# Two more TensorE products behind each unit of the dense part, in the first layer of a two-layer GNN

**Profile.** The page is one execution under the profiler, slowest core; times in us unless marked ns, Lnnn a source line. Parts: engine busy times, 40 slices in busy tenths (PEclk is TensorE's granted clock), DMA queues, the critical chain, the costliest instruction groups (busy, mean ns, idle before and its releaser), DMA issues.

```text
span 3235.6 us, 59003 instructions
## 1 busy us (share of the span) xinstructions
PE 2130.5 (66%) x12737; PEld 1823.3 (56%) x12738; DVE 1613.0 (50%) x5775; ACT 788.2 (24%) x2328; POOL 2390.4 (74%) x2533
## 2 busy tenths in 40 slices
PE   1477888898896666666745767677776644444444
PEld 0466677777786666666643446456654634434433
DVE  6567654466443343433436766766677333333233
ACT  3511122212221111111103544444444100000000
POOL 6777777777777777777747777777777777777776
PEclk9777667756776666656657879888898655555555
DMA  6333456644563433434322224245543422222222
GB/s 182 104 109 105 113 148 169 166 131 131 160 165 104 118 103 104 113 104 110 105 65 54 53 61 126 77 117 133 133 116 85 128 64 75 70 70 76 64 75 61
DMA packets 458587, 343.60 MB, mean 106 GB/s; under 512 B 134845, under 2 KB 415241, under 8 KB 458261
## 3 DMA queue, kind: packets, MB, share of 16 engines
q0 software_dynamic: 79616, 163.02, 19.2%
q1 hardware_dynamic: 313803, 143.57, 16.7%
q10 hardware_dynamic: 64842, 33.67, 3.6%
HBM read 314.38 MB, written 25.67 MB: 105 GB/s over the span
## 4 chain that ended last, share of the span: by engine, by line
POOL 30%; PE 29%; issue 20%; DVE 10%; DVEq 6%; DMA 3%; ACT 1%; POOLq 0%; ACTq 0%
POOL ring L602 29%; PE bank L1491 12%; PE bank L1598 7%; PE bank L1579 7%; DVEq L1375 2%; DVE work L1307 1%; DVE agg L1035 1%; DMA ring<-h_table,idx 1%; DVE SS L1027 1%; DVE work L1305 1%; DMA ring<-g_table,idx 1%; DVE win_a L1323 1%; DVE agg L1314 1%; PE bank L1523 1%; ACT agg L825 1%
## 5 line engine op out<-in xcount | busy, mean ns | idle before, releaser
L602 POOL DMA_INDIRECT ring<-g_table,idx x1244 | 1177.8, 947 | 406.8 <-issue 370.6
L602 POOL DMA_INDIRECT ring<-h_table,idx x1204 | 1143.4, 950 | 394.0 <-issue 349.4
L1491 PE MATMUL bank<-SS,ring 128*128 128x80 f32 x4976 | 988.5, 351 | 608.6 <-DMA ring<-g_table,idx 397.2
L1491 PEld LDWEIGHTS bank<-SS,ring 128*128 128x128 f32 x4976 | 938.5, 265 | 728.7 <-issue 548.4
L1035 DVE TENSOR_TENSOR agg<-agg,bank 128x80 f32 (+1 forms) x933 | 191.9, 234 | 1084.3 <-PE bank L1491 1048.8
L1579 PE MATMUL bank<-work,agg 128*128 128x490 bf16 x984 | 306.7, 438 | 189.1 <-DVE work L1305 111.3
L825 ACT ACTIVATE agg<-agg 128x128 bf16<-128x128 bf16 x984 | 314.6, 390 | 339.9 <-DVE agg L1314 280.8
L1323 DVE TENSOR_TENSOR win_a<-win_a,bank 128x490 f32 x544 | 359.5, 661 | 71.5 <-PE bank L1579 68.4
L1027 DVE TENSOR_SCALAR SS<-bank,dst_tab,w_tab 128x80 f32<-128x80 f32 x1248 | 363.8, 353 | 17.3 <-DVE work L1138 10.9
L725 ACT ACTIVATE es<-ef 128x256 f32<-128x256 f32 x390 | 160.6, 412 | 774.9 <-DVE agg L1035 715.0
L1491 PE MATMUL bank<-SS,es 128*66 128x80 f32 x2488 | 328.9, 292 | 5.3 <-ACT es L727 5.3
(11 more groups left out here) (203 smaller groups left out, 1363.7 us busy)
## 6 DMA issues: line engine op xcount, KB each, us to landing
ef<-in_edge_attr SPq DMA_DIRECT2D x390, 128.0 KB
work<-h_table SPq DMA_DIRECT2D x114, 320.0 KB
work<-g_table SPq DMA_DIRECT2D x114, 320.0 KB, 4.3
ring<-g_table,idx POOLq DMA_INDIRECT x1244
ring<-h_table,idx POOLq DMA_INDIRECT x1204
x_table<-work ACTq DMA_DIRECT2D x14, 448.0 KB, 3.3
g_table<-work ACTq DMA_DIRECT2D x14, 448.0 KB, 3.0
work<-x_table ACTq DMA_DIRECT2D x14, 448.0 KB
```

Source lines behind the costliest of these rows:

```text
L602: pool.indirect_dma_start(ring[0:rows, u, k * D:(k + 1) * D], None, table[:, :], bass.IndirectOffsetOnAxis(ap=idx[0:rows, par, u, k:k + 1] ...
L1491: last = mm(to, left, tiles[0:rows, k, :], start=(k == 0), stop=(k == K - 1))
```

**Starting point.**

| | before |
|---|---|
| median of 3 runs | 3234.88 us (3234.51 to 3235.98) |
| the profiled execution | 3237.48 us, span 3235.6 us |
| PE busy | 2130.5 us (66%) |
| DVE busy | 1613.0 us (50%) |
| ACT busy | 788.2 us (24%) |
| POOL busy | 2390.4 us (74%) |
| granted clock, mean | 0.697 |
| chain that ended last | POOL 30%, PE 29%, issue 20%, DVE 10% |
| L602 gathers | x2448, 947 and 950 ns |
| L1579 first layer, product of a unit | x328, mean 555 ns |
| L1598, products of apply, both layers | x2352, 281 ns |

**Computes.**

```python
h = jnp.maximum(_layernorm(x), 0.0)
# layer 0
eh = edge_feat @ weight_edge                       # 64 -> 128
agg = segment_sum(eh + h[src], dst, num_nodes)
deg = segment_sum(ones, dst, num_nodes)
x = x + relu((agg * clip(deg, 1)**-0.5) @ weight + bias)
h = jnp.maximum(_layernorm(x), 0.0)
# layer 1: GCN with self loops, norm = dinv[row] * w * dinv[col]
x = x + relu(segment_sum((h @ W)[row] * norm, col, n) + b)
```

**Modification.** Behind each unit of the first layer, `BUSY` = 2 products of the constant `iota_h` with itself, 128 x 128 by 128 x 490, go into bank 5, which nothing reads in this stage. The small window of the edge sums, which lay in bank 5, moves to bank 6, where `fl` lies too; so the first `apply` of a flush waits for the last edge sum to be added.

```diff
@@ -70,6 +70,7 @@
     WD = 5
+    BUSY = 2
     NW = NB * WD
@@ -213,7 +214,7 @@
         hb = [bank[3], bank[4]]
         fl = bank[6][:, 0:DW]
-        ewin = bank[5][0:DX, 0:EW]
+        ewin = bank[6][0:DX, 256:256 + EW]
         degs = bank[6][:, 0:2 * G].rearrange("p (g j) -> p g j", j=2)
@@ -1579,6 +1580,9 @@
                         last = mm(hb[par][:, 0:NW], left[:, h, n, :], vb[par][h],
                                   start=(h == 0 and n == 0), stop=(h == tiles - 1 and n == parts - 1))
                 last.then_inc(L.hot_done, 1)
+                if L is L0:
+                    for _ in range(BUSY):
+                        mm(bank[5][:, 0:NW], iota_h[:, 0:P], iota_h[:, 0:NW], start=True, stop=True)
@@ -1593,6 +1597,8 @@
                 if t == 0:
                     pe.wait_ge(L.hot_added, f * UB + (UA + UB + 2))
                     pe.wait_ge(L.flushed, f + 1)
+                    if L is L0:
+                        pe.wait_ge(edge_added, f * HE + (JA * HE + HE + 1))
                 pe.wait_ge(L.block_in[t % GS], f * (16 * FS // GS) + 16 * (t // GS + 1))
```

**After the run.** The kernel needs nearly the same time, 0.47% less.

The kernel with the change takes 3219.24 us (median of 5 runs, 3216.25 to 3222.76), the one before 3234.88 us (5 runs, 3232.31 to 3236.41). The ratio is 0.9953 with an interval of 0.9938 to 0.9967: faster by half a per cent, 15.6 us.

The account below looks back on a forecast made before the run. GpSimd's gathers were taken as the bound, with TensorE late between 600 and 1000 us: 15 missing gathers gave -19 us at most, less 2 to 3 us of losses, so 3218 us, range 3210 to 3243.

Parts of the forecast that it names:

- The limit: GpSimd's gathers, 600 to 1000 us: about 15 of 1.25 us missing because TensorE is late, so -19 us at most.
- The small loss that was subtracted: Taken off the 19 us: 2 to 3 us for a late idx transfer or the first bodies.
- The sum: Whole kernel: -19 us at most, less 2 to 3 us, giving 3218 us.
- The clock: First layer's mixed body: three such products per unit, as in the second layer, raise the granted clock from 0.51 to 0.84.
- The step that failed: First layer's mixed body: at the faster clock it shrinks from 62.4 us to some 55 us, paced by VectorE.
- its upper bound, the missing gathers: GpSimd between 600 and 1000 us: about 15 missing gathers of 1.25 us, 19 us to gain at most.
- the term below it: Mixed body some 55 us plus flush body about 40 us make 95 us, under the gathers' 100 us.
- The other side: First layer: clock stays at 0.5, six bodies and four before cost 110 to 150 us, about 3360 us; slower 0.18.

**Why the prediction was right, and where a step of it was wrong.**

In the first layer, a "mixed body" is a stretch in which the products of the dense edges ("units") stand between the sums of the gathered chunks, with VectorE working for both; the "flush body" behind it is TensorE's alone for the most part. The two follow one another six times, and one mixed with one flush body is called a period.

**The limit, right but for a little.** The prediction said that GpSimd's gathers set the end wherever they don't wait, that 15 of them were missing between 600 and 1000 us because TensorE was late, and that 19 us was therefore the most to be had, 16 or so after small losses: 3218 us. Measured were 3219.24 us, 15.6 us less than 3234.88 us, and in the trace 319 gathers in that stretch instead of 304. The small loss that was subtracted, a late transfer of indices, did not occur in the profiled run: the one wait of 4.5 us for it was down to 0.3 us. And 19 us was not quite the most: the two profiled executions differ by 21.2 us, and the first layer's last gather began at 1565.10 us instead of 1585.78 us, 20.7 us earlier, since 1.4 us had been lost ahead of 600 us too. The sum held all the same: what is left of it, some 3 us, is within the spread of the runs after (3216.25 to 3222.76 us).

**The clock, right.** It said that two more products of 490 columns for each unit would bring the first layer's mix to that of the second, and the granted clock from 0.51 to about 0.84. It rose to 0.92. The pure count of instructions doesn't do this: with products of 16 columns at the same 544 places the mixed body was at 0.60, and the kernel took 3246.18 us against 3235.22 us. The Trainium skill, "TensorE: Matmul & The Clock Gate", "Part 1: The HAM clock gate", says that the default state is throttled and that activity releases the throttle. The release by activity agrees with this trace; but the same part ties it to how busy the engine has been, and here a TensorE that the profile shows busy 51.7 of 62.4 us was left at 0.51, while one busy 46.5 of 64.0 us was granted 0.92. The measurement decides: in this pair the higher share of busy time in the profile went with the lower clock.

**The step that failed: the faster clock was to shorten the mixed body.** The prediction had it shrink from 62.4 us to some 55 us, paced by VectorE's 47.4 us of busy time, and with a flush body of about 40 us made 95 us of a period. It measured 64.0 + 39.2 = 103 us. VectorE was already pacing the mixed body at the low clock, at 6.46 us for a chunk before and 6.41 us after. Its busy time hides this: in each chunk there are 0.98 us in which it runs nothing, ahead of the units, 0.97 us of them the load of their offsets into registers. What is in its chain but not in its busy time was left out of the bound, and no row stood behind the 55 us. Likewise TensorE's 83% of busy time was taken for a limit in the mixed body, and it was none: with the products only in the first two thirds of it, those 44 us ran at a clock of 0.92 instead of 0.53 and took 44.6 us, the products included, instead of 44.0 us, and the kernel gained nothing (ratio 1.0015, 1.0005 to 1.0025). A slip on the way had no effect: the old 51.7 us of work at a clock of 0.84 instead of 0.51 are 31 us by the two clocks, not 34 us. With the new products TensorE was forecast busy for 51 us and was so for 46.5 us.

**The main cause of the outcome.** The flush body behind the mixed one is bound by TensorE throughout, and before the change it was entered at the low clock: the two chunks of sums and the two calls of `apply` at the passage took 8.95 us, after the change 5.38 us. That is 3.6 us in the flush that was looked at. Over all six, the time from the last unit's product to the adding of the flush result fell from 44.3 us to 40.3 us, 24 us in sum; half of it is paid back, as the mixed bodies with the added products in them grew from 55.5 us to 57.4 us between their first and last unit, 12 us in sum. From flush to flush it was 105.1 us before ((958.81 - 433.31) / 5) and 102.8 us after ((938.45 - 424.21) / 5). The first mixed body began 7.8 us earlier (326.20 instead of 334.00 us), for the most part by the products in the four bodies "A" ahead of it: with the products only there it began at 328.07 us, with no added products there between 331.4 and 335.3 us. With the 12.6 us of the six periods TensorE was 20.4 us earlier at the last flush (938.45 instead of 958.81 us).

The products behind the last 12 units of each mixed body alone, 144 of the 544, gave all of the gain: 3217.40 us against 3235.22 us, ratio 0.9948 (0.9931 to 0.9965). The products in the bodies A alone gave 3232.61 us against 3235.22 us.

**Why 103 us a period is enough, though the gathers need 100.** The prediction needed a period under 100 us for the gathers never to wait. At 103 us they hardly waited either, since a gather may run ten chunks ahead of the addition that frees its slot, so that TensorE's lateness has to add up first. Before, it grew by 5 us a period, and the first gather wait of over 1 us came at about 600 us, after two periods and a half, so after some 13 us of lateness. After, it grew by about 3 us a period, some 17 us in all six, but from a start that was 7.8 us earlier. These are estimates from the periods and from the traces' time stamps. So the sum came out through its upper bound, the missing gathers, and not through the term below it: the condition that the prediction set for it, 95 us a period, was not met, and that the slack covered the difference was luck.

**The other side.** The strongest way to a slower kernel, the clock staying at 0.5 with 110 to 150 us lost by the time that the products take, did not come about: the mixed body was granted 0.92. No run had wide products at the low clock throughout.

**What to carry to other kernels.**

When TensorE's clock is low in one stage, ask first which engine paces that stage. Here it was VectorE, and the higher clock was worth nothing there, but it was worth 4 us each time to the TensorE-bound stage that came next; filler products right ahead of that stage (144) did as much as filler everywhere (544). Take another engine's pace from the distance between two like instructions in its timeline, not from its busy time. And before the size of a gain is forecast, count what the bounding engine is missing: here 15 gathers of 1.25 us gave 19 us, and the medians came out 15.6 us apart, the two profiled executions 21.2 us.

**What the runs showed that was not expected.**

- VectorE stands still for 0.98 us in each chunk of a mixed body, at either clock and with the same pace of the chunk, while it loads the units' offsets into registers.
- Products of 16 columns are not free. 544 of them made the kernel slower by a ratio of 1.0029; the first flush was added at 440.1 us of the span instead of 433.3 us, so most of the loss came before the second mixed body, and the last one at 968.8 us instead of 958.8 us. How much of that is the products' own time at the low clock was not measured apart.
- The wide products are not free either: with 48 of them in the first two thirds of a mixed body and none at its end, the mixed body took 57.0 us from its first to its last unit instead of 55.5 us, and the kernel lost a ratio of 1.0015.
- The fewer products did at least as well: 144 gave a ratio of 0.9948 and 544 gave 0.9953, intervals overlapping. Whether fewer still would do was not tried, and neither was the combination of these 144 with those of the bodies A.
